# A new order of gates, ups, spreads and residues in an attention and mixture-of-experts block

## The chip, the cores and the metric

The kernel runs on the eight cores of one Trainium2 chip. Each core computes 512 of the 4096 tokens of the output (half of one of four sequences of 1024) and holds all weights itself; nothing passes between cores. The metric is the device time of the slowest core in microseconds (us).

## The reference

An attention layer and a mixture of experts, each followed by a residual and a layer norm. The model width is 128.

```python
Q, K, V = x @ W1 + b1, x @ W2 + b2, x @ W3 + b3
attn = softmax(Q @ K.T * 128 ** -0.5)
x = layernorm(x + attn @ V @ W4 + b4)
scores = sigmoid(x @ gate_w.T)                  # 64 experts
# of 8 groups the 4 best by the sum of their two best scores + bias;
# of those the 8 best experts; weights scores / their sum * 2.5
for each expert e:
    y += w[:, e] * ((silu(x @ We_gate[e]) * (x @ We_up[e])) @ We_down[e])
y += (silu(x @ Ws_gate) * (x @ Ws_up)) @ Ws_down  # shared expert
out = layernorm(x + y)
```

All 64 experts are computed for all tokens, with a weight of zero where an expert is not chosen. An expert's inner width is 64.

## The kernel before

The tokens of a core stay turned, features on the 128 partitions and 512 tokens along a row. Two experts of inner width 64 make a *pair* of width 128: q = 1 to 32; q = 0 is the shared expert. Two pairs make a *group* of weights, g = 0 to 15, 384 KB, one transfer.

Every large product runs in three matmuls (`split3`, L230 to L234): each operand is a rounded part `hi` and its residue `lo`, and hi x hi, lo x hi and hi x lo are added in PSUM. ScalarE makes a group's hi (`split_group`), GpSimd its residue w_lo (`rest_of_group`, L854).

For a pair the steps are:

- `gate(q)` and `up(q)` on TensorE, into a PSUM bank each, 512 columns in fp32. `silu(q)` on ScalarE reads the gate's bank.
- The routing weight of each expert must multiply each of its 64 rows. For q = 1 to 4 TensorE makes this with a matmul (`spread(q)`, L633) and VectorE multiplies. From q = 5 on it comes by two broadcast transfers per pair from a scratch in device memory (`load_spread`, L377) into eight slots of w_spread.
- For two pairs of three GpSimd multiplies silu by the spread weight (`weigh(q)`, L901) and VectorE then by up (`hidden(q)`); for the third VectorE does both (`gate(q)` of VectorE, L1147, then `hidden(q)`).
- `split_hidden(q)` on ScalarE and `rest_of_hidden(q)` on VectorE (L1166) make the hi and lo of the hidden values. I call the latter rest(q).
- `down(q)` on TensorE adds the pair's output into bank 6. Sums of all pairs stay there.

Each engine runs its instructions in the order in which the program lists them, and waits on semaphores. A bank is written anew only when its last reader is done; which bank a gate or an up has (the tables EARLY_GATE, GATE, LATE_GATE, KEPT_UP, LATE_UP, SPREAD) so says for whom it waits (`gate_bank_free`, `up_bank_free`). TensorE first does gates 1 to 12 with ups 1 to 4 while VectorE works out the routing (a chain of small instructions that ends in w_full, L1102), turns the weights (`turn_weights`), and then, after a stretch written out by hand with the spreads and the first downs, runs the loop from q = 9: up(q), gate(q + 8), down(q - 4). An up(q) of the loop waits for rest(q - 4), whose bank it takes.

Ahead of that stand the attention and the first norm. Their last part, in two halves of 256 tokens, is a chain through all engines: residual and statistics on VectorE, a root on GpSimd, x1 on VectorE, `turn_x1` on TensorE, hi on ScalarE, lo on VectorE, `logits` on TensorE. Filler matmuls on zeros (`turn_idle`, L409) keep TensorE busy in it.

The transfers of weights and spreads are issued by SyncE in one list: groups 0 to 11 at the start, then the routing rows to the scratch, then the spreads 5 to 32, with groups 12 to 15 behind the spreads named in LOADS_BEHIND. A late group's load waits until its slot's pairs have been through down. REST_BEHIND names behind which pair's weigh GpSimd makes the residues of groups 9 to 15, `split_after` behind which silu ScalarE makes their hi.

At the end the last pair is done in halves, its down product goes straight to turned tiles of 128 tokens (`last_down`), the sum of all others is added by a matmul with the identity (`turn_sum`), and the last norm follows tile by tile.

## Time and profile before

| | |
|---|---|
| time, median of 3 runs (lowest, highest) | 113.77 us (113.33, 114.11) |
| profiled execution | 113.93 us |
| its spans, cores 0 to 7 | 111.3, 112.2, 111.9, 110.2, 110.5, 110.4, 110.9, 110.0 us |
| TensorE busy, of a span of 112.2 us | 103.8 us (93%), 515 matmuls |
| VectorE, ScalarE, GpSimd busy | 84.5, 73.2, 67.6 us |
| moved by DMA | 15.25 MB |

The profile shows the slowest core, here core 1. PE is TensorE's matmuls, PEld its weight loads, DVE VectorE, ACT ScalarE, POOL GpSimd, SP SyncE; q behind a name is its queue. In a row of the timeline stand start and duration in us, the engine, the line, the operation, out<-in by the program's names and the shape; a bracket gives idle time before it and who ended it. The ends of matmuls are modelled, and consecutive ones overlap in the rows.

### The profile page before, as it was taken

To read this page: it belongs to the slowest core of one execution; us is meant where nothing else is said; L and a number is where in the kernel's file an instruction comes from. 1 tells how busy PE (TensorE), PEld (TensorE's weight loads), DVE (VectorE), ACT (ScalarE), POOL (GpSimd) and SP (SyncE) were. 2 spreads that over 40 slices of the span, in tenths; PEclk is the share of its full clock that TensorE was granted. 3 is DMA by queue.
4 is the path that set the end of the run, shared out by engine and by line. 5 is a ranking of instruction groups with operands and counts; after the bars stand their busy time and mean duration, and the time that the engine had idled before them with its cause. 6 is when DMAs were issued, how large, how long until landed. Compare 5 with 4: busy or idle time off the path is not lost.

```text
span 112.2 us, 1722 instructions; the slowest of 8 cores (110.0 to 112.2 us)
## 1 busy us (share of the span) xinstructions
PE 103.8 (93%) x515; PEld 82.7 (74%) x515; DVE 84.5 (75%) x228; ACT 73.2 (65%) x132; POOL 67.6 (60%) x53
## 2 busy tenths in 40 slices
PE   5999999999989999999889999999888999999950
PEld 2797889995767876568568888888657888888840
DVE  1366998963979888896689697879483787999671
ACT  5257999995219996987486798666743462445631
POOL 0044990099940063997947979969799998800000
...
GB/s 89 167 267 289 291 331 342 305 5 3 3 0 0 6 0 0 47 50 205 201 173 241 239 259 233 231 229 232 276 155 150 131 44 149 3 0 0 0 0 94
DMA packets 7737, 15.25 MB, mean 136 GB/s; under 512 B 1264, under 2 KB 1648, under 8 KB 7728
## 3 DMA queue, kind: packets, MB, share of 16 engines
...
HBM read 14.75 MB, written 0.39 MB: 135 GB/s over the span
## 4 chain that ended last, share of the span: by engine, by line
PE 50%; DMA 15%; SPq 11%; POOL 11%; DVE 4%; issue 4%; ACT 3%; POOLq 0%; DVEq 0%
DMA w_spread<-w_scratch 13%; PE ps L232 12%; PE ps L234 11%; PE ps L233 11%; SPq L377 10%; POOL w_lo L854 5%; POOL act_g L901 4%; PE ps L471 3%; PE ps L409 2%; PE ps L481 2%; DMA w_scratch<-w_rows 2%; PE ps L402 2%; POOL rstd L858 1%; ACT L779 1%; SPq L371 1%
## 5 line engine op out<-in xcount | busy, mean ns | idle before, releaser
L901 POOL TENSOR_TENSOR act_g<-act_g,w_spread 128x512 f32<-128x512 f32 x20 | 25.6, 1299 | 5.8 <-DMA w_spread<-w_scratch 5.8
L687 ACT ACTIVATE hid_hi<-ps 128x512 fp32r<-128x512 f32 (+2 forms) x36 | 20.8, 585 | 11.8 <-DVE ps L1157 5.3
L854 POOL TENSOR_TENSOR w_lo<-w_raw,shared_room 128x768 fp32r<-128x768 f32 x12 | 22.2, 1847 | 8.5 <-DVE masked L1077 8.0
L234 PE MATMUL ps<-x1T_hi,w_lo 128*128 128x512 f32 (+1 forms) x69 | 26.1, 378 | 0.0
L779 ACT ACTIVATE act_g<-ps 128x512 f32<-128x512 f32 x28 | 16.6, 599 | 9.3 <-PE ps L234 8.7
L1166 DVE TENSOR_TENSOR hid_lo<-ps,hid_hi 128x512 fp32r<-128x512 f32 x31 | 21.0, 683 | 2.1 <-ACT hid_hi L687 2.0
L232 PE MATMUL ps<-x1T_hi,shared_room 128*128 128x512 f32 (+1 forms) x49 | 19.5, 398 | 1.3 <-POOL w_lo L854 0.9
L233 PE MATMUL ps<-x1T_lo,shared_room 128*128 128x512 f32 (+1 forms) x49 | 19.1, 390 | 0.0
L1157 DVE TENSOR_TENSOR ps<-act_g,ps 128x512 f32<-128x512 f32 x19 | 13.1, 692 | 5.8 <-PE ps L234 3.7
L234 PEld LDWEIGHTS ps<-x1T_hi,w_lo 128*128 128x128 f32 x69 | 12.9, 188 | 2.6
L232 PEld LDWEIGHTS ps<-x1T_hi,shared_room 128*128 128x128 f32 x49 | 9.2, 188 | 4.9 <-POOL w_lo L854 1.8
L234 PE MATMUL ps<-hid_hi,w_lo 128*128 128x512 f32 x31 | 12.2, 394 | 0.0
L854 POOL TENSOR_TENSOR w_lo<-w_raw,w_hi 128x768 fp32r<-128x768 f32 x4 | 7.3, 1839 | 5.8 <-ACT w_hi L687 5.8
L233 PEld LDWEIGHTS ps<-x1T_lo,shared_room 128*128 128x128 f32 x49 | 9.2, 189 | 2.0
L687 ACT ACTIVATE shared_room<-w_raw 128x768 fp32r<-128x768 f32 x12 | 10.0, 847 | 0.8 <-DMA w_raw<-w_pairs 0.8
L232 PE MATMUL ps<-hid_hi,shared_room 128*128 128x512 f32 x23 | 9.1, 394 | 0.0
L233 PE MATMUL ps<-hid_lo,shared_room 128*128 128x512 f32 x23 | 9.0, 392 | 0.0
L232 PE MATMUL ps<-x1T_hi,w_hi 128*128 128x512 f32 (+1 forms) x20 | 7.3, 364 | 0.2 <-ACT gated L687 0.2
L854 POOL TENSOR_TENSOR shared_room<-x_tok,shared_room 128x512 fp32r<-128x512 f32 x2 | 2.6, 1282 | 8.1 <-ACT shared_room L687 8.1
L1147 DVE TENSOR_TENSOR ps<-act_g,ps 128x512 f32<-128x512 f32 x8 | 5.5, 691 | 2.3 <-PE ps L234 2.2
L233 PE MATMUL ps<-x1T_lo,w_hi 128*128 128x512 f32 (+1 forms) x20 | 7.0, 349 | 0.0
L234 PEld LDWEIGHTS ps<-hid_hi,w_lo 128*128 128x128 f32 x31 | 5.8, 188 | 1.3
...
## 6 DMA issues: line engine op xcount, KB each, us to landing
...
```

The source lines that it names most:

```text
L232: nc.tensor.matmul(to, lhs[0], rhs[0], start=start, stop=False)
L233: nc.tensor.matmul(to, lhs[0], rhs[1], start=False, stop=False)
L234: return nc.tensor.matmul(to, lhs[1], rhs[0], start=False, stop=stop)
L377: sp.dma_start(w_spread[k * F:(k + 1) * F, spread_slot(q), :], w_scratch[2 * (q - 1) + k:2 * (q - 1) + k + 1, :].to_broadcast([F, HALF])). ...
L471: mm = nc.tensor.transpose(cols(TURN[j] + h, t), probs[:, j, k * P:(k + 1) * P], ident)
L687: return nc.scalar.activation(to, of, ACT.Copy, **more)
L779: nc.scalar.activation(silu_of(q), ps[:, gate_bank(q), :], ACT.Silu).then_inc(sem["silu_sb"], 1)
L854: return nc.gpsimd.tensor_tensor(to, a, hi.bitcast(F32), ALU.subtract)
L901: nc.gpsimd.tensor_tensor(silu_of(q), silu_of(q), w_spread[:, spread_slot(q), :], ALU.mult).then_inc(sem["weighted_sb"], 1)
L1147: v.tensor_tensor(hidden_of(q), silu_of(q), hidden_of(q), ALU.mult).then_inc(sem["late_gated_sb"], 1)
L1157: v.tensor_tensor(hidden_of(q), silu_of(q), hidden_of(q), ALU.mult).then_inc(sem["hid_sb"], 1)
L1166: v.tensor_tensor(to, hidden_of(q), hid_hi[units(q), hid_slot(q), :].bitcast(F32), ALU.subtract).then_inc(sem["hid_lo_sb"], 1)
```

## The change

It has these parts:

- TensorE: two of four fillers before turn_x1(1) give way to the first half of gate(3); banks of gates, ups and spreads are dealt anew; gate(13) comes before spread(1), up(7) before gate(14), spread(4) before down(2). The shared expert's lo product of down reads 128 rows instead of 64; the added rows of its weights are zeros.
- VectorE: the first norm's statistics tile by tile; the residues of the first hidden values in another order, rest(5) directly behind rest(4).
- ScalarE: silu(12) before the copy of the turned weights; hidden values 1 to 3 split around silu(13) and group 8; group 12 split one step sooner.
- SyncE and GpSimd: groups 12, 14 and 15 loaded one or two spreads sooner; residues of groups 9 and 11 to 15 made one to three pairs sooner.
- The tail on TensorE: three tiles of the last down before the first sum.

TensorE at the turning of the second half of x1, before the change (L409 the fillers, L510 turn_x1, L232 to L234 gate(2) of the first half):

```order
L409 MATMUL ps<-act_g 128x512 x4
L510 MATMUL ps<-first,x 128x128 [waits x1T_lo_sb,x1_sb]
L510 MATMUL ps<-first,x 128x128
L232 MATMUL ps<-x1T_hi,w_hi 128x256 [waits w_lo_sb]
L233 MATMUL ps<-x1T_lo,w_hi 128x256
L234 MATMUL ps<-x1T_hi,w_lo 128x256
```

and after it (L415 the fillers, L516 turn_x1):

```order
L415 MATMUL ps<-act_g 128x512 x2
L232 MATMUL ps<-x1T_hi,w_hi 128x256 [waits w_lo_sb]
L233 MATMUL ps<-x1T_lo,w_hi 128x256
L234 MATMUL ps<-x1T_hi,w_lo 128x256
L516 MATMUL ps<-first,x 128x128 [waits x1T_lo_sb,x1_sb]
L516 MATMUL ps<-first,x 128x128
L232 MATMUL ps<-x1T_hi,w_hi 128x256 [waits w_lo_sb]
L233 MATMUL ps<-x1T_lo,w_hi 128x256
L234 MATMUL ps<-x1T_hi,w_lo 128x256
```

Two fillers have gone, and three half matmuls of gate(3) stand before the transposes.

TensorE around the first spreads, before, from up(6) on (L633 the spreads, L605 and L606 the shared expert's down, last row the start of gate(13)):

```order
L232 MATMUL ps<-x1T_hi,w_hi 128x512 [waits up_sb]
L233 MATMUL ps<-x1T_lo,w_hi 128x512
L234 MATMUL ps<-x1T_hi,w_lo 128x512
L633 MATMUL ps<-wT,chooser 128x512 [waits wT_hi_sb,wT_lo_sb,silu_sb,chooser_sb]
L633 MATMUL ps<-wT,chooser 128x512 [waits rows_sb]
L605 MATMUL ps<-hid_hi,shared_hi 128x512 [waits shared_down_sb,hid_lo_sb]
L606 MATMUL ps<-hid_hi,shared_lo 128x512
L633 MATMUL ps<-wT,chooser 128x512 [waits hid_lo_sb]
L232 MATMUL ps<-x1T_hi,shared_room 128x512 [waits silu_sb,w_lo_sb]
```

and after (L637 the spreads, L609 and L610 the shared expert's down):

```order
L232 MATMUL ps<-x1T_hi,w_hi 128x512 [waits up_sb]
L233 MATMUL ps<-x1T_lo,w_hi 128x512
L234 MATMUL ps<-x1T_hi,w_lo 128x512
L232 MATMUL ps<-x1T_hi,shared_room 128x512 [waits silu_sb,w_lo_sb]
L233 MATMUL ps<-x1T_lo,shared_room 128x512
L234 MATMUL ps<-x1T_hi,w_lo 128x512
L637 MATMUL ps<-wT,chooser 128x512 [waits wT_hi_sb,wT_lo_sb,rows_sb,chooser_sb]
L637 MATMUL ps<-wT,chooser 128x512 [waits silu_sb]
L609 MATMUL ps<-hid_hi,shared_hi 128x512 [waits shared_down_sb,hid_lo_sb]
L610 MATMUL ps<-hid_hi,shared_lo 128x512
L637 MATMUL ps<-wT,chooser 128x512 [waits hid_lo_sb]
```

gate(13) has moved in front of spread(1), which now waits for the copy of the routing rows (rows_sb), and no longer for a silu.

GpSimd from weigh(6) on, before (L901 weigh, L854 a group's residue, groups 9 and 10):

```order
L901 TENSOR_TENSOR act_g<-act_g,w_spread 128x512 [waits spread_in1,silu_sb]
L901 TENSOR_TENSOR act_g<-act_g,w_spread 128x512 [waits spread_in2,silu_sb]
L901 TENSOR_TENSOR act_g<-act_g,w_spread 128x512 [waits spread_in4,silu_sb]
L854 TENSOR_TENSOR w_lo<-w_raw,shared_room 128x768 [waits w_hi_sb]
L901 TENSOR_TENSOR act_g<-act_g,w_spread 128x512 [waits spread_in5,silu_sb]
L854 TENSOR_TENSOR w_lo<-w_raw,shared_room 128x768 [waits w_hi_sb]
L901 TENSOR_TENSOR act_g<-act_g,w_spread 128x512 [waits spread_in7,silu_sb]
```

and after (L912 weigh, L865 residues of groups 9, 10 and 11):

```order
L912 TENSOR_TENSOR act_g<-act_g,w_spread 128x512 [waits spread_in1,silu_sb]
L912 TENSOR_TENSOR act_g<-act_g,w_spread 128x512 [waits spread_in2,silu_sb]
L865 TENSOR_TENSOR w_lo<-w_raw,shared_room 128x768 [waits w_hi_sb]
L912 TENSOR_TENSOR act_g<-act_g,w_spread 128x512 [waits spread_in4,silu_sb]
L912 TENSOR_TENSOR act_g<-act_g,w_spread 128x512 [waits spread_in5,silu_sb]
L865 TENSOR_TENSOR w_lo<-w_raw,shared_room 128x768 [waits w_hi_sb]
L912 TENSOR_TENSOR act_g<-act_g,w_spread 128x512 [waits spread_in7,silu_sb]
L865 TENSOR_TENSOR w_lo<-w_raw,shared_room 128x768 [waits w_hi_sb]
```

The residue of group 9 now stands before weigh(9), and that of group 11 behind weigh(12).

```diff
--- before.py
+++ after.py
@@ -39,8 +39,8 @@
 
 LEAD = 8
 LAG = 4
-LOADS_BEHIND = (9, 12, 17, 20)
-REST_BEHIND = (9, 10, 13, 16, 19, 22, 24)
+LOADS_BEHIND = (8, 12, 16, 18)
+REST_BEHIND = (7, 10, 12, 13, 16, 19, 22)
 
 
 def late(q):
@@ -182,15 +182,15 @@
         X1_TURN = 6
         LOGITS = 7
         SHARED = 5
-        EARLY_GATE = (0, 2, 4)
-        GATE = (0, 2)
-        LATE_GATE = (7, 2, 0)
-        KEPT_UP = (1, 3)
-        SPREAD = (4, 7, 5, 7)
-        LATE_UP = (3, 1, 4, 5)
+        EARLY_GATE = (0, 2, 6)
+        MIDDLE_GATE = (4, 0, 2)
+        LATE_GATE = (7, 4, 0)
+        KEPT_UP = (1, 3, 7, 1)
+        SPREAD = (7, 4, 5, 7)
+        LATE_UP = (3, 1, 2, 5)
         WT_BANK = 7
         SUM = 6
-        LAST_UP = (5, 2)
+        LAST_UP = (5, 4)
         Y_TURN = (0, 7, 1, 3)
 
         sem = {}
@@ -317,26 +317,32 @@
             return sem["w_lo_sb"], g + 1
 
         def gate_bank(q):
-            if q < 12:
-                return EARLY_GATE[(q - 1) % 3]
-            return GATE[q % 2] if q < 17 else LATE_GATE[(q - 17) % 3]
+            if q < 4:
+                return EARLY_GATE[q - 1]
+            if q < 13:
+                return MIDDLE_GATE[(q - 4) % 3]
+            return {13: 0, 14: 0, 15: 4, 16: 0}[q] if q < 17 else LATE_GATE[(q - 17) % 3]
 
         def gate_bank_free(q):
 
-            if q == 17:
-                return rest_done(4)
-            return sem["silu_sb"], q - (2 if 11 < q < 17 else 3)
+            if q in (15, 17):
+                return rest_done({15: 2, 17: 4}[q])
+            return sem["silu_sb"], {5: 1, 6: 2, 13: 11, 14: 13, 16: 14}.get(q, q - 3)
 
         def up_bank(q):
             if late(q):
                 return LATE_UP[(q - KEPT - 1) % 4]
-            return KEPT_UP[(q - 1) % 2]
+            return KEPT_UP[q - 1]
 
         def up_bank_free(q):
 
+            if q == 3:
+                return sem["exp_sb"], 2
             if q < 7:
-                return sem["up_sb"], {3: 1, 4: 2, 5: 4, 6: 3}[q]
-            return rest_done({7: 1, 8: 3}.get(q, q - 4))
+                return sem["up_sb"], {4: 1, 5: 2, 6: 4}[q]
+            if q == 7:
+                return sem["silu_sb"], 12
+            return rest_done({8: 3}.get(q, q - 4))
 
         def spread_bank(q):
 
@@ -539,11 +545,11 @@
             project(1)
             mix_two(0, range(1, TPH))
             mix_two(1)
-            turn_idle(2, GATE[0])
+            turn_idle(2, EARLY_GATE[0])
             turn_x1(0)
             project(2)
             project(3)
-            turn_idle(1, GATE[0])
+            turn_idle(1, EARLY_GATE[0])
             logits(0)
 
             def halves(to, lhs, rhs, c, stop=True):
@@ -562,7 +568,7 @@
 
             def gate(q, c=None):
                 pe.wait_ge(*split_done(group_of(q)[0]))
-                if q > 3:
+                if q > 4:
                     pe.wait_ge(*gate_bank_free(q))
                 mm = halves(ps[:, gate_bank(q), :], split_pair(q, slice(0, P)), (x1T_hi[:, :], x1T_lo[:, :]), c)
                 if c != 0:
@@ -579,23 +585,21 @@
 
                 for c in range(2):
                     if c:
-                        pe.wait_ge(sem["silu_sb"], 30)
+                        pe.wait_ge(sem["silu_sb"], LAST - 2)
                     else:
                         pe.wait_ge(*up_bank_free(LAST))
                     x1s = (part(x1T_hi, c), part(x1T_lo, c))
                     split3(part(ps[:, LAST_UP[c], :], c), split_pair(LAST, slice(P, 2 * P)), x1s).then_inc(sem["up_ps"], 1)
 
-            def last_down(c):
+            def last_down(j):
                 hi, lo = (m[:, hid_slot(LAST), :] for m in (hid_hi, hid_lo))
-                pe.wait_ge(sem["hid_lo_sb"], LAST + c + 1)
-                for j in range(2 * c, 2 * c + 2):
-                    split3(cols(Y_TURN[j], 0), (tile(hi, j), tile(lo, j)), split_pair(LAST, slice(2 * P, W)), start=True, stop=False)
-
-            def turn_sum(c):
-
-                pe.wait_ge(sem["yT_sb"], c + 1)
-                for j in range(2 * c, 2 * c + 2):
-                    nc.tensor.matmul(cols(Y_TURN[j], 0), tile(yT, j), ident, start=False, stop=True).then_inc(sem["yt_ps"], 1)
+                pe.wait_ge(sem["hid_lo_sb"], LAST + j // 2 + 1)
+                split3(cols(Y_TURN[j], 0), (tile(hi, j), tile(lo, j)), split_pair(LAST, slice(2 * P, W)), start=True, stop=False)
+
+            def turn_sum(j):
+
+                pe.wait_ge(sem["yT_sb"], j // 2 + 1)
+                nc.tensor.matmul(cols(Y_TURN[j], 0), tile(yT, j), ident, start=False, stop=True).then_inc(sem["yt_ps"], 1)
 
             def shared_down():
 
@@ -603,7 +607,7 @@
                 pe.wait_ge(sem["shared_down_sb"], 1)
                 both = hid_hi[:, hid_slot(0), :]
                 nc.tensor.matmul(ps[:, SUM, :], shared_hi[:, P:2 * P], both, start=True, stop=False)
-                nc.tensor.matmul(ps[:, SUM, :], shared_lo[units(0), P:2 * P], both[units(0), :], start=False, stop=False).then_inc(sem["dn_ps"], 1)
+                nc.tensor.matmul(ps[:, SUM, :], shared_lo[:, P:2 * P], both, start=False, stop=False).then_inc(sem["dn_ps"], 1)
 
             def down(q):
                 pe.wait_ge(*rest_done(q))
@@ -623,20 +627,21 @@
 
                 if q == 1:
                     pe.wait_ge(sem["chooser_sb"], 1)
-                    pe.wait_ge(sem["silu_sb"], 9)
+                    pe.wait_ge(sem["rows_sb"], 1)
                     pe.wait_ge(sem["wT_hi_sb"], 1)
                     pe.wait_ge(sem["wT_lo_sb"], 1)
                 elif q == 2:
-                    pe.wait_ge(sem["rows_sb"], 1)
+                    pe.wait_ge(sem["silu_sb"], 10)
                 else:
-                    pe.wait_ge(*rest_done({3: 0, 4: 2}[q]))
+                    pe.wait_ge(*rest_done({3: 0, 4: 1}[q]))
                 nc.tensor.matmul(hidden_of(q), choose(q), wT[:, :], start=True, stop=True).then_inc(sem["spread_ps"], 1)
 
 
             shared_gate_up(0)
             gate(1, 0)
             up(1, 0)
-            turn_idle(4, X1_TURN)
+            turn_idle(2, EARLY_GATE[1])
+            gate(3, 0)
             turn_x1(1)
             gate(2, 0)
             up(2, 0)
@@ -645,24 +650,25 @@
             for q in range(1, HALVED):
                 gate(q, 1)
                 up(q, 1)
-            for q in range(HALVED, KEPT + 1):
-                gate(q)
-                up(q)
+            gate(3, 1)
+            up(3)
+            gate(4)
+            up(4)
             for q in range(KEPT + 1, TURNED_AT):
                 gate(q)
             turn_weights()
             up(5)
             up(6)
+            gate(13)
             spread(1)
             spread(2)
             shared_down()
             spread(3)
-            gate(13)
+            up(7)
             gate(14)
             down(1)
-            up(7)
+            spread(4)
             down(2)
-            spread(4)
             gate(15)
             down(3)
             up(8)
@@ -676,9 +682,13 @@
             last_up()
             for q in range(LAST - LAG, LAST):
                 down(q)
-            for c in range(2):
-                last_down(c)
-                turn_sum(c)
+            for j in range(3):
+                last_down(j)
+            for j in range(2):
+                turn_sum(j)
+            last_down(3)
+            for j in range(2, 4):
+                turn_sum(j)
 
 
         @block.scalar
@@ -802,15 +812,16 @@
             copy_up(4)
             for q in range(5, 12):
                 silu(q)
+            silu(12)
             act.wait_ge(sem["wT_ps"], 1)
             copy(wT[0:E, :], ps[0:E, WT_BANK, :]).then_inc(sem["wT_hi_sb"], 1)
             split_hidden(0)
-            silu(12)
             split_group(7)
-            for q in range(1, 4):
-                split_hidden(q)
             silu(13)
+            split_hidden(1)
+            split_hidden(2)
             split_group(8)
+            split_hidden(3)
             silu(14)
             split_group(9)
             silu(15)
@@ -993,12 +1004,13 @@
                 ve.wait_ge(sem["res_sb"], j + 1)
                 v.bn_stats(bn[:, j, :], x_res(j)).then_inc(sem["bn_sb"], 1)
 
-            def moments(h):
+            def moments(j):
+                ve.wait_ge(sem["bn_sb"], j + 1)
+                hold(ve)
+                v.bn_aggr(mv[:, j, :], bn[:, j, :]).then_inc(sem["mv_sb"], 1)
+
+            def variances(h):
                 two = slice(2 * h, 2 * h + 2)
-                for j in range(2 * h, 2 * h + 2):
-                    ve.wait_ge(sem["bn_sb"], j + 1)
-                    hold(ve)
-                    v.bn_aggr(mv[:, j, :], bn[:, j, :]).then_inc(sem["mv_sb"], 1)
                 ve.wait_ge(sem["mv_sb"], 2 * h + 2)
                 v.tensor_scalar(var_eps[:, two], mv[:, two, 1], EPS, None, ALU.add).then_inc(sem["ve_sb"], 1)
 
@@ -1114,9 +1126,11 @@
             inverse(0)
             residual(0)
             stats(0)
+            moments(0)
             residual(1)
             stats(1)
-            moments(0)
+            moments(1)
+            variances(0)
             inverse(1)
             normalise(0)
             turned_x1_lo(0)
@@ -1124,7 +1138,9 @@
             residual(3)
             stats(2)
             stats(3)
-            moments(1)
+            moments(2)
+            moments(3)
+            variances(1)
             one_more(0)
             sigmoid(slice(0, 1))
             normalise(1)
@@ -1183,15 +1199,17 @@
             rest_of_hidden(0)
             hidden(1)
             hidden(2)
+            rest_of_hidden(1)
             hidden(3)
-            rest_of_hidden(1)
             rest_of_hidden(2)
+            gate(5)
             rest_of_hidden(3)
-            gate(5)
             hidden(4)
+            hidden(5)
             rest_of_hidden(4)
-            hidden(5)
-            for q in range(6, LAST):
+            rest_of_hidden(5)
+            hidden(6)
+            for q in range(7, LAST):
                 if not weighted_on_pool(q):
                     gate(q)
                 hidden(q)
@@ -1255,7 +1273,7 @@
 
 def split_after(g):
 
-    return {11: 9, 12: 11, 13: 13, 14: 16, 15: 18}[g]
+    return {11: 9, 12: 10, 13: 13, 14: 16, 15: 18}[g]
 
 
 # ---- launch: eight cores; the host only lays the data out ----
```

## Rows read from the trace of the kernel before

**Rows 1.** The list of cores: span and mean granted clock of each.

```profile
core 1: 112.2 us, clock 1.000
core 2: 111.9 us, clock 0.989
core 6: 110.9 us, clock 0.992
```

**Rows 2.** Busy us (x) of PE, PEld, DVE, ACT, POOL; clock, DMA share, GB/s; core 1.

```profile
60.00:65.00 5.00, 5.00 (x24) 4.00 (x23) 3.86 (x8) 4.11 (x8) 4.25 (x4) 1.00 1.01 231
```

**Rows 3.** Timeline of TensorE, core 1: start, duration, line, operation, tiles, count.

```profile
30.12 1.04 PE L409 MATMUL ps<-act_g 128*128 128x512 bf16 x4
31.27 0.44 PE L510 MATMUL ps<-first,x 128*128 128x128 f32 x2
36.26 0.50 PE L232 MATMUL ps<-x1T_hi,w_hi 128*128 128x512 f32 x1 [0.23 <-ACT gated L687]
38.47 0.40 PE L232 MATMUL ps<-x1T_hi,w_hi 128*128 128x512 f32 x1
43.64 0.47 PE L232 MATMUL ps<-x1T_hi,shared_room 128*128 128x512 f32 x1
44.77 0.48 PE L232 MATMUL ps<-x1T_hi,w_hi 128*128 128x512 f32 x1
46.62 0.70 PE L633 MATMUL ps<-wT,chooser 128*128 128x512 f32 x2 [0.21 <-DVE wT L1182]
47.67 0.49 PE L606 MATMUL ps<-hid_hi,shared_lo 64*128 64x512 f32 x1
48.44 0.39 PE L232 MATMUL ps<-x1T_hi,shared_room 128*128 128x512 f32 x1
```

**Rows 4.** Timeline of ScalarE, core 1: silu(4), then silu(5) to silu(11).

```profile
38.81 0.60 ACT L779 ACTIVATE gated<-ps 128x512 f32<-128x512 f32 x1
39.78 4.42 ACT L779 ACTIVATE act_g<-ps 128x512 f32<-128x512 f32 x7
```

**Rows 5.** Timeline of VectorE, core 1, with what ended an idle time.

```profile
43.06 0.88 DVE L1102 TENSOR_SCALAR w_full<-w_raw,w_inv 128x128 f32<-128x128 f32 x4
45.78 0.69 DVE L1182 TENSOR_TENSOR wT<-ps,wT 64x512 fp32r<-64x512 f32 x1
46.50 0.69 DVE L1166 TENSOR_TENSOR hid_hi<-ps,hid_hi 64x512 fp32r<-64x512 f32 x1
47.23 1.29 DVE L1153 TENSOR_TENSOR ps<-gated,ps 128x512 f32<-128x512 f32 x2
54.49 0.69 DVE L1166 TENSOR_TENSOR hid_lo<-ps,hid_hi 128x512 fp32r<-128x512 f32 x1 [1.04 <-ACT hid_hi L687]
```

**Rows 6.** Timeline of TensorE, core 1: down(4) and up(9).

```profile
55.24 0.50 PE L232 MATMUL ps<-hid_hi,w_hi 128*128 128x512 f32 x1 [0.50 <-DVE hid_lo L1166]
57.20 0.50 PE L232 MATMUL ps<-x1T_hi,shared_room 128*128 128x512 f32 x1 [0.31 <-DVE hid_lo L1166]
```

**Rows 7.** Timeline of GpSimd, core 1: weigh(9) and weigh(10).

```profile
57.70 1.30 POOL L901 TENSOR_TENSOR act_g<-act_g,w_spread 128x512 f32<-128x512 f32 x1 [1.69 <-DMA w_spread<-w_scratch]
61.55 1.31 POOL L901 TENSOR_TENSOR act_g<-act_g,w_spread 128x512 f32<-128x512 f32 x1 [0.75 <-DMA w_spread<-w_scratch]
```

**Rows 8.** Timeline of SyncE's DMA queue, core 1: spreads, then group 12.

```profile
48.10 6.08 SPq L377 DMA_DIRECT2D w_spread<-w_scratch  x10
54.23 0.57 SPq L371 DMA_DIRECT2D w_raw<-w_pairs  x1
```

**Rows 9.** The view of tile w_spread: its transfers, core 1.

```profile
DMA to landing us min/median/max: 3.1/5.4/8.5
```

**Rows 10.** Who waited for whom, TensorE, 33 to 112 us, core 1.

```profile
PE ps L232 <- POOL w_lo L854: 0.9, 2, 0.6
```

**Rows 11.** Timeline of TensorE on core 2: gate(29).

```profile
84.01 0.50 PE L232 MATMUL ps<-x1T_hi,shared_room 128*128 128x512 f32 x1 [0.37 <-POOL w_lo L854]
```

**Rows 12.** Timeline of TensorE, core 1: the first sums of the tail.

```profile
106.19 0.71 PE L598 MATMUL ps<-first,gated 128*128 128x128 f32 x4
```

## The prediction

> **What bounds the kernel now.** I read the list of cores first. The slowest core, 1, spans 112.2 us, core 2 spans 111.9 and core 6 only 110.9, all at nearly full clock [rows 1]. The profiled execution took 113.93 us, 1.73 more than its slowest span; the median of the runs is 113.77, so the two stand within 0.2. Then the busy shares: TensorE is busy 5.00 of 5.00 us between 60 and 65 us, while the DMA engines' share is 1.01 at 231 GB/s [rows 2]. So TensorE is the bound, DMA is full beside it, and only time in which TensorE stands still, or does filler, can be won. The third view is the timeline of TensorE. A matmul of 512 columns follows the one before by 0.233 us: up(3), gate(4) and up(4) take 2.21 us from 36.26 to 38.47, nine matmuls with the first late by a tenth [rows 3]. What a bracket names as idle is shorter than the loss, since it counts from the modelled end; I take losses from start to start.
>
> **First stretch, up to the weights' turn.** (a) Before turn_x1(1) stand four filler matmuls, 30.12 to 31.05, and the transposes start at 31.27 [rows 3], when x1 is there. Now two fillers and half of gate(3) (three matmuls of 256 columns, 0.35) end at 30.94, still before 31.27: free, and gate(3) is 0.35 shorter later. (b) up(3) stood until 36.26 for ScalarE's copy of up(1) [rows 3]. In bank 7 it needs only the exp of the logits, long done. That is 0.50 with the slow first matmul. gate(5) then starts at 37.62, not 38.47 [rows 3]. (c) Something takes a place there: gate(7) now uses bank 4 after gate(4), and ScalarE's chain of silus is not moved. silu(4) runs from 38.81 for 0.60, silu(5) from 39.78 [rows 4]. So gate(7), which could start at 39.0, starts at 39.5, and gate(8) at 40.5 instead of 40.3: 0.6 lost with the slow first matmuls. (d) gate(12) waits for silu(9) instead of silu(10); 0.24 of the start at 43.64 [rows 3] goes. It ends at 44.05, not 44.42. The routing weights are there at 43.94 (43.06 plus 0.88) [rows 5], so the transposes can start. Of 0.85 won, 0.37 is left. Had I taken (c) for nothing, it would be 0.9; had every gate of 7 to 12 to wait for ScalarE, zero.
>
> The statistics of VectorE are cut into single steps, aggregation 0 before residual 1. It is the same number of instructions on a chain that TensorE waits for; one aggregation is some 0.2 us. I take nothing, with 0.1 either way.
>
> **Second stretch, spreads.** up(5) starts at 44.40 instead of 44.77 [rows 3]. gate(13) now stands before spread(1). spread(1) started at 46.62, when wT_lo (45.78 plus 0.69) was there [rows 3, 5]; now wT_lo is there at about 46.2, TensorE comes at 46.58, with gate(13) done: 0.70 of work that no longer follows. The 64-row matmul at 47.67 is followed 0.8 later by gate(13) at 48.44 [rows 3], for two matmuls; over 128 rows that is 0.5, so about 0.3 less. After spread(3) TensorE stands at 47.8, against 48.44 plus 0.70: 1.35 ahead.
>
> This isn't kept whole, for the residuals' chain on VectorE is the next to be late. It ran 0.69 per step and 0.60 from step to step when nothing waits (46.50, 47.23) [rows 5]. Now rest(0) starts at 46.2 and hidden(1) at 47.05, when spread(1) is out. hidden(1), hidden(2), rest(1), hidden(3), rest(2), gate(5), rest(3) are seven steps of 0.60 with one wait of 0.25 for ScalarE: hidden(4) at 51.5, done at 52.2. ScalarE has silu(15) before its copy, which then runs from 52.7 to 53.3, and rest(4) from 53.35 to 54.05, against 54.49 plus 0.69 [rows 5]. down(4) starts at 54.1 instead of 55.24 [rows 6]: 1.1 ahead. Here the gain of the 64-row matmul is hidden: without it TensorE still reaches down(4) before 54.1. Then up(9) stood until 57.20 for rest(5) [rows 6]. In the new order rest(5) follows rest(4) at once, done at 54.7, and up(9) starts at 55.55. So the loop begins **1.65 us** sooner. Bounds: 1.1 if rest(5) is as late as before beside rest(4), 2.1 if silu(15) isn't in the way.
>
> **The loop: transfers.** SyncE issues the spreads from 48.10, ten in 6.08 us, and group 12 at 54.23, behind spread 9 [rows 8]. Now the routing rows are 0.37 sooner, and group 12 stands before spread 9. GpSimd's weigh(9) started at 57.70 and weigh(10) at 61.55, both waiting for their spread, with group 12 between them: 3.85 us apart [rows 7]. So spread 9 will be late. Lowest: 57.65 less 0.37, plus 384 KB at 231 GB/s (1.7) [rows 2]: 59.0. Highest: plus the whole 3.85: 61.1. I take 59.4, nearer to the low end, since spread 10's own bytes are in the 3.85. weigh(9) takes 1.3, hidden(9) 0.65, and rest(8) behind it on VectorE 0.75, so rest(8) is done at 62.1. up(12) needs it, and would come at 55.55 + 3 x 2.10 = 61.85: **0.3 lost**, 1.35 left.
>
> The Trainium skill's page "DMA: Bandwidth & Descriptors" (section "Queues, rings and completion order") says that each DMA engine takes the descriptors of its ring in order, though a later one may finish first. By that, the spread is late by the group's bytes alone: the low end, with no loss at up(12).
>
> Is the loop kept fed? GpSimd does group 9 after weigh(7), in the time in which it stood, and 11 to 15 one to three weighs sooner; the sum of its work is the same. With 1.85 for a residue and 1.3 for a weigh, weigh(13) ends at 68.5 and rest(12) at 69.8; up(16) wants it at 70.6. Group 13 is done at 74.6 for gate(27) at 77.6, group 14 at 80.5 for gate(29) at 81.8. TensorE's two waits for w_lo on core 1 are 0.9 idle in all [rows 10] and, with 0.16 each that the modelled ends hide, **1.25** from start to start; they go. Core 2 has one, 0.37 idle [rows 11], some **0.5**. Moved loads of groups 14 and 15 put spreads 17, 19 and 20 back by 1.7; these have over 4 us until their up.
>
> **Tail.** last_down(2) fills the wait before the sums at 106.19 [rows 12], 0.13; with the statistics behind it I take **0.1**.
>
> **Sum.** Core 1: 112.2 - 1.35 - 1.25 - 0.1 = 109.5. Core 2: 111.9 - 1.35 - 0.5 - 0.1 = 109.95, now the slowest; core 6, with no such wait, 109.5. With 1.73 around it 111.7, against the median's footing 111.5: I say **111.6 us**.
>
> **Rivals.**
> 1. No loss at up(12): spread 9 lands at 59.0. For it speaks that DMA's rate is known; against, that no spread landed so soon behind a group. Core 2 ends at 109.65, time 111.3. The Trainium skill's ring order gives the same. Chance 0.20.
> 2. Spread 9 is late by the whole 3.85. rest(8) is done at 63.8, up(12) starts at 63.85, 0.35 later than before (57.20 + 3 x 2.10 = 63.5). The front's gain is gone and the residues' gain left: core 1 111.2, time 112.9. Chance 0.13.
> 3. Slower than before: spread 9 takes as long as the slowest spread of the trace, 8.5 us from issue [rows 9]. Issued at 53.85 it lands at 62.35 and up(12) starts at 65.1, 1.6 later than before. Core 2: 111.9 + 1.6 - 0.5 - 0.1 = 112.9, time 114.6. It decides from a landing at 61.65 on, where up(12) starts 0.9 late and core 2 ends at core 1's old 112.2. Against it: that 8.5 belongs to a time with a longer queue. Chance 0.05.
>
> **Numbers.** The forecast has 0.62. Its own range is 111.1 to 112.1 (the 2.1 and the 1.1 of the front, the 0.1 of the statistics). The range for 8 in 10 takes in rival 1 with the front's upper bound, 110.8, and most of rival 2, 112.9. What this kernel's measurement can tell is about 1%: faster means under 112.6. The forecast and rival 1 lie there, and a little of rival 2: 0.84. Within 1%: the rest of rival 2 and most of rival 3, 0.13. Slower 0.03.
>
> **What would show it.** up(3) without a wait, and gates 7 and 8 waiting for silus on TensorE's timeline; gate(5) 0.85 sooner. gate(13) directly before the first spread, and down(4) still waiting for VectorE's rest, at about 54.1. up(9) at 55.6 (times of core 1, if x1 comes as now). weigh(9) waiting for its spread until 59 to 60, and a small wait at up(12). No wait for w_lo from 75 us on. TensorE's busy time is lower by two fillers. I am wrong if up(12) or up(16) stands for over 1 us, if the gates from 9 on wait for ScalarE too, or if the logits of the second half come later than before.

## The result, and the profile after

The changed kernel took **112.44 us** (median of 4 runs, 112.20 to 112.68) against 113.94 (113.33 to 114.60) for the kernel before in the same comparison: a ratio of **0.985, 95% interval 0.981 to 0.990**, so 1.5 us faster. The time lies in the forecast's range of 110.8 to 112.9, but 0.8 above the 111.6 that I named. The profiled execution took 112.68 us, 1.78 more than its slowest span.

The page of the changed kernel, with the busy time of each engine, and then its list of cores, which answers to [rows 1]:

```profile
span 110.9 us, 1723 instructions; the slowest of 8 cores (108.9 to 110.9 us)
PE 100.2 (90%) x516; PEld 80.6 (73%) x516; DVE 83.8 (76%) x228; ACT 72.2 (65%) x132; POOL 67.3 (61%) x53
```

```profile
core 0: 109.1 us, clock 1.000
core 3: 110.2 us, clock 0.995
core 4: 110.9 us, clock 0.995
core 5: 108.9 us, clock 0.991
```

The slowest core is now 4, and the cores lie 2.0 apart: something delays some of them and not others. In the other three executions the slowest is core 5, core 2 beside 3, and core 3, at 110.4 to 110.7, so it is not tied to one core. I read core 5 first, the fastest, where nothing does. The clock does not set them apart (0.991 on the fastest, 0.995 on the slowest). To compare cores, I count from the first matmul of the second half's logits, since cores reach it at 31.9 to 33.6. On core 5 that is 32.70, on core 1 of the kernel before 32.64, so 0.06 is to be added to the prediction's times. TensorE's timeline on core 5, up to the spreads:

```profile
30.19 0.60 PE L415 MATMUL ps<-act_g 128*128 128x512 bf16 x2
31.33 0.44 PE L516 MATMUL ps<-first,x 128*128 128x128 f32 x2 [0.19 <-DVE x L1020]
37.73 0.39 PE L232 MATMUL ps<-x1T_hi,w_hi 128*128 128x512 f32 x1
39.60 0.47 PE L232 MATMUL ps<-x1T_hi,w_hi 128*128 128x512 f32 x1 [0.30 <-ACT gated L789]
40.59 0.47 PE L232 MATMUL ps<-x1T_hi,w_hi 128*128 128x512 f32 x1
44.52 0.48 PE L232 MATMUL ps<-x1T_hi,w_hi 128*128 128x512 f32 x1
46.00 0.39 PE L232 MATMUL ps<-x1T_hi,shared_room 128*128 128x512 f32 x1
46.69 0.62 PE L637 MATMUL ps<-wT,chooser 128*128 128x512 f32 x2
47.39 0.40 PE L610 MATMUL ps<-hid_hi,shared_lo 128*128 128x512 f32 x1
47.63 0.39 PE L637 MATMUL ps<-wT,chooser 128*128 128x512 f32 x1
47.86 0.39 PE L232 MATMUL ps<-x1T_hi,w_hi 128*128 128x512 f32 x1
54.06 0.50 PE L232 MATMUL ps<-hid_hi,w_hi 128*128 128x512 f32 x1 [0.50 <-DVE hid_lo L1182]
```

Two fillers stand before the transposes at 31.33. gate(5) starts at 37.73 (forecast 37.62 and the 0.06), gate(7) at 39.60 after a wait for silu(4), gate(8) at 40.59 for silu(5) (forecast 39.5 and 40.5), up(5) at 44.52 (44.40). gate(13), at 46.00, stands ahead of spread(1) at 46.69 (46.58), and up(7), behind spread(3), starts at 47.86. Then the stream meets the one wait that is left: down(4) at 54.06 for rest(4) (forecast 54.1). The same stretch on VectorE and ScalarE:

```profile
45.52 0.69 DVE L1198 TENSOR_TENSOR wT<-ps,wT 64x512 fp32r<-64x512 f32 x1
47.20 1.29 DVE L1169 TENSOR_TENSOR ps<-gated,ps 128x512 f32<-128x512 f32 x2 [0.26 <-PE ps L637]
53.31 1.29 DVE L1182 TENSOR_TENSOR hid_lo<-ps,hid_hi 128x512 fp32r<-128x512 f32 x2 [0.47 <-ACT hid_hi L697]
```

```profile
52.69 1.08 ACT L697 ACTIVATE hid_hi<-ps 128x512 fp32r<-128x512 f32 x2
```

wT is done at 46.21, the chain of seven steps begins at 47.20, ScalarE's copy comes at 52.69 and rest(4) at 53.31 (forecast 52.7 and 53.35), and rest(5) follows it in the same row, which had no room for one before [rows 5]. Relative to the logits up(9), the start of the loop, comes at 22.86 instead of 24.57: **1.70 sooner, where 1.65 was forecast**. down(5), the third step of the loop, starts at 24.26 instead of 26.07 on every core, 1.81 sooner: up(9) no longer waits, and the slow first matmul behind its wait (0.1) has gone too. I use down(5) as the mark below.

Then core 4, which ends last. GpSimd, VectorE and TensorE from the ninth spread on:

```profile
56.41 1.85 POOL L865 TENSOR_TENSOR w_lo<-w_raw,shared_room 128x768 fp32r<-128x768 f32 x1
61.03 2.52 POOL L912 TENSOR_TENSOR act_g<-act_g,w_spread 128x512 f32<-128x512 f32 x2 [2.77 <-DMA w_spread<-w_scratch]
```

```profile
62.43 0.70 DVE L1173 TENSOR_TENSOR ps<-act_g,ps 128x512 f32<-128x512 f32 x1 [2.34 <-POOL act_g L912]
63.04 0.68 DVE L1182 TENSOR_TENSOR hid_lo<-ps,hid_hi 128x512 fp32r<-128x512 f32 x1
```

```profile
63.78 0.50 PE L232 MATMUL ps<-x1T_hi,shared_room 128*128 128x512 f32 x1 [1.26 <-DVE hid_lo L1182]
```

Read upward it is one chain: up(12) stands 1.26 for rest(8), rest(8) comes behind hidden(9), hidden(9) waits for weigh(9), and weigh(9) waits 2.77 for its spread. From start to start it costs 1.5. Before, weigh(9) came at 57.70 [rows 7]. Core 3 shows a second wait, at up(10):

```profile
55.01 2.54 POOL L912 TENSOR_TENSOR act_g<-act_g,w_spread 128x512 f32<-128x512 f32 x2 [2.24 <-DMA w_spread<-w_scratch]
```

```profile
59.00 0.50 PE L232 MATMUL ps<-x1T_hi,shared_room 128*128 128x512 f32 x1 [1.18 <-DVE hid_lo L1182]
```

Here it is weigh(6) that waits, for spread 6. The whole chip, worked out from the trace of each core: landings after the logits' matmul, and what the turns with up(10) and up(12) take over 2.10.

| core | spread 6 | spread 9 | lost at up(10) | lost at up(12) | end |
|---|---|---|---|---|---|
| 0 | 19.71 | 26.00 | 0.05 | 0.00 | 76.10 |
| 1 | 21.86 | 27.21 | 1.14 | 0.00 | 77.27 |
| 2 | 21.51 | 27.55 | 0.76 | 0.64 | 77.47 |
| 3 | 22.17 | 26.79 | 1.42 | 0.00 | 77.52 |
| 4 | 20.69 | 27.81 | 0.07 | 1.51 | 77.81 |
| 5 | 19.76 | 26.05 | 0.05 | 0.00 | 76.16 |
| 6 | 20.16 | 27.20 | 0.08 | 0.97 | 77.14 |
| 7 | 20.46 | 26.75 | 0.09 | 0.48 | 76.66 |

Before, spread 6 landed at 20.2 to 20.7 and spread 9 at 24.3 to 25.8, neither wait stood on any core, cores 3 to 7 ended at 78.05 to 78.19, and cores 0 to 2, with waits for w_lo, at 79.41, 79.51 and 78.87. No wait for w_lo is left on any core. So undisturbed cores gained 1.95, and the core that ends last 79.51 - 77.81 = 1.7. Of this 0.45 does not show in the spans (112.2 to 110.9), as core 4 comes to the logits at 33.09, core 1 before at 32.64; other kernels with the same first part come at 31.9 to 33.2, so I take it for scatter and not for a doing of the change.

### The profile page after: what moved, and what is told of

It is laid out like the page before. It is cut to its first block, busy times and chain, and to the rows that moved or that the text cites. A ratio compares the mean times of both kernels' runs of the same rounds, so it can differ in the third digit from the quotient of the medians.

```text
span 110.9 us, 1723 instructions; the slowest of 8 cores (108.9 to 110.9 us)
## 1 busy us (share of the span) xinstructions
PE 100.2 (90%) x516; PEld 80.6 (73%) x516; DVE 83.8 (76%) x228; ACT 72.2 (65%) x132; POOL 67.3 (61%) x53
## 4 chain that ended last, share of the span: by engine, by line
PE 56%; DMA 14%; ACT 9%; DVE 7%; POOL 6%; SPq 3%; issue 2%; DVEq 0%; POOLq 0%
PE ps L232 17%; PE ps L234 16%; PE ps L233 16%; DMA w_raw<-w_pairs 8%; DMA w_spread<-w_scratch 6%; POOL w_lo L865 3%; PE ps L487 2%; ACT gated L735 2%; ACT gated L789 2%; PE ps L477 2%; ACT gated L697 1%; POOL rstd L869 1%; POOL act_g L912 1%; ACT L789 1%; DVE gated L981 1%
## 5 line engine op out<-in xcount | busy, mean ns | idle before, releaser
L912 POOL TENSOR_TENSOR act_g<-act_g,w_spread 128x512 f32<-128x512 f32 x20 | 25.5, 1304 | 4.6 <-DMA w_spread<-w_scratch 4.6
L865 POOL TENSOR_TENSOR w_lo<-w_raw,shared_room 128x768 fp32r<-128x768 f32 x12 | 22.1, 1850 | 8.0 <-DVE masked L1089 8.0
L234 PE MATMUL ps<-x1T_hi,w_lo 128*128 128x512 f32 (+1 forms) x70 | 26.2, 375 | 0.0
L232 PE MATMUL ps<-x1T_hi,shared_room 128*128 128x512 f32 (+1 forms) x49 | 19.4, 396 | 1.3 <-DVE hid_lo L1182 1.3
L234 PEld LDWEIGHTS ps<-x1T_hi,w_lo 128*128 128x128 f32 x70 | 13.1, 188 | 2.6
L232 PEld LDWEIGHTS ps<-x1T_hi,shared_room 128*128 128x128 f32 x49 | 9.2, 188 | 4.1 <-DVE hid_lo L1182 2.2
L234 PE MATMUL ps<-hid_hi,w_lo 128*128 128x512 f32 x31 | 12.2, 393 | 0.0
L865 POOL TENSOR_TENSOR w_lo<-w_raw,w_hi 128x768 fp32r<-128x768 f32 x4 | 7.3, 1836 | 7.4 <-ACT w_hi L697 7.4
L232 PE MATMUL ps<-hid_hi,shared_room 128*128 128x512 f32 x23 | 9.1, 394 | 0.0
L232 PE MATMUL ps<-x1T_hi,w_hi 128*128 128x512 f32 (+1 forms) x21 | 7.7, 365 | 0.4 <-ACT gated L789 0.4
L865 POOL TENSOR_TENSOR shared_room<-x_tok,shared_room 128x512 fp32r<-128x512 f32 x2 | 2.6, 1278 | 7.1 <-ACT shared_room L697 7.1
L234 PEld LDWEIGHTS ps<-hid_hi,w_lo 128*128 128x128 f32 x31 | 5.8, 188 | 1.3
```

The lines of the kernel that those rows point to most:

```text
L232: nc.tensor.matmul(to, lhs[0], rhs[0], start=start, stop=False)
L234: return nc.tensor.matmul(to, lhs[1], rhs[0], start=False, stop=stop)
L865: return nc.gpsimd.tensor_tensor(to, a, hi.bitcast(F32), ALU.subtract)
L912: nc.gpsimd.tensor_tensor(silu_of(q), silu_of(q), w_spread[:, spread_slot(q), :], ALU.mult).then_inc(sem["weighted_sb"], 1)
```

## The experiments

The theory after the result: three parts act apart, the front (1.8 sooner on every core), the residues (the waits for w_lo), and group 12's load ahead of spread 9, which gives back up to 1.5 on the worst core. The rivals: the front's gain is the 128-row matmul; the residues gain nothing by themselves; the late spreads come from TensorE being ahead, whatever the load.

The first four ran on one chip at nearly full clock, beside the kernel before at 113.67. The changed kernel was not among them; what they are set against of it is the trace above and the ratios.

**E1, the front without the new loads and residues.** From the changed kernel:

```diff
-LOADS_BEHIND = (8, 12, 16, 18)
-REST_BEHIND = (7, 10, 12, 13, 16, 19, 22)
+LOADS_BEHIND = (9, 12, 17, 20)
+REST_BEHIND = (9, 10, 13, 16, 19, 22, 24)
-    return {11: 9, 12: 10, 13: 13, 14: 16, 15: 18}[g]
+    return {11: 9, 12: 11, 13: 13, 14: 16, 15: 18}[g]
```

> The changed kernel with the three lists of late weight groups (loads, residues on GpSimd, hi parts on ScalarE) as before; everything else of the change stays. Theory A (the gain is made before the loop, a part of it is lost again because group 12 is loaded ahead of spread 9): down(5) comes 1.8 us sooner after the second logits than before, as in the changed kernel; up(12) doesn't wait, since spread 9 lands as before; but groups 13 and 14 are late for their gates on most cores now, since TensorE is 1.8 us ahead and the residues are not: stalls of 1 to 2 us near 78 to 84 us. Time 112.5 to 113.3. Rival B (the residues' lists carry most of the gain and the front's gain is lost in the loop whatever they are): 113.5 or more.

Measured: 112.99 us, ratio 0.993 (0.990 to 0.996). down(5) is at 24.26 again, and spread 9 lands at 23.8 to 25.2, so up(12) never stands. But now every core ends behind an undisturbed one, by 0.5 to 1.9. Six of the eight stand idle for w_lo, cores 3, 6 and 7 among them, which did not before; cores 4 and 5 (0.5 and 0.9 behind) show hardly an idle time. The view of who waited for whom, TensorE, core 1, and its timeline on core 6:

```profile
PE ps L232 <- POOL w_lo L865: 1.0, 3, 0.5
```

```profile
61.18 0.50 PE L232 MATMUL ps<-x1T_hi,shared_room 128*128 128x512 f32 x1 [0.20 <-POOL w_lo L865]
70.45 0.50 PE L232 MATMUL ps<-x1T_hi,shared_room 128*128 128x512 f32 x1 [0.65 <-POOL w_lo L865]
```

These are gate(19) and gate(23); on other cores it is gate(27) or gate(29). I had expected waits of 1 to 2 us at the last two alone, and they are 0.2 to 0.65 each, from gate(19) on. The cores end at 76.65 to 78.02, against the undisturbed 76.1. A TensorE that is 1.8 ahead meets the residues, which GpSimd makes no sooner. The front alone is thus worth 0.7 of its 1.8 on the chip's time.

**E2, the new loads and residues in the kernel before** (the same three lines, the other way round).

> The kernel before with only the three lists of late weight groups as in the change. Theory A: the waits for w_lo at gates 27 and 29 go (0 to 1.25 us, by core), spread 9 lands later but TensorE is later too, so up(12) waits 0.3 at most: 113.0 to 113.5, no more than 0.8 us of the 1.5. Rival B: 112.4 to 112.8, most of the gain.

Measured: 113.03 us, 0.995 (0.993 to 0.998). The waits for w_lo are gone on all cores, which end at 78.06 to 78.24, within 0.2 of each other. Spread 9 lands at 26.5 to 28.1, as late as in the changed kernel; the timeline of GpSimd, core 1:

```profile
59.94 2.54 POOL L901 TENSOR_TENSOR act_g<-act_g,w_spread 128x512 f32<-128x512 f32 x2 [1.69 <-DMA w_spread<-w_scratch]
```

Yet it costs only 0.05 on core 5, 0.15 on core 4 and nothing on the others at up(12), since TensorE comes there 1.8 later. So the late spread comes from the order of the transfers and not from the faster front, and the front only turns it into a wait: the third rival falls.

**E3, group 12's load behind spread 9 again.**

```diff
-LOADS_BEHIND = (8, 12, 16, 18)
+LOADS_BEHIND = (9, 12, 16, 18)
```

> The changed kernel with the load of group 12 issued behind spread 9 as before, instead of ahead of it. Theory A (that load delays spread 9, and so up(12)): weigh(9) starts 1.5 to 2 us sooner, the wait at up(12), 0 to 1.4 us on the eight cores, is gone, and the slowest core is 0.5 to 0.8 us faster: 111.7 to 112.0. Rival C (the spreads are late because TensorE comes sooner to transfers that start at nearly the same time, whatever their order): weigh(10) and so up(13) wait instead, time within 0.3 of the changed kernel's 112.4.

Measured: **111.49 us**, 0.981 (0.976 to 0.986). SyncE's queue on core 4, here and then in the changed kernel:

```profile
47.75 6.22 SPq L383 DMA_DIRECT2D w_spread<-w_scratch  x10
54.02 0.58 SPq L377 DMA_DIRECT2D w_raw<-w_pairs  x1
```

```profile
48.21 4.93 SPq L383 DMA_DIRECT2D w_spread<-w_scratch  x8
53.19 0.58 SPq L377 DMA_DIRECT2D w_raw<-w_pairs  x1
53.82 4.92 SPq L383 DMA_DIRECT2D w_spread<-w_scratch  x8
```

and GpSimd on core 4 of E3:

```profile
57.63 1.29 POOL L912 TENSOR_TENSOR act_g<-act_g,w_spread 128x512 f32<-128x512 f32 x1 [0.29 <-DMA w_spread<-w_scratch]
60.44 1.29 POOL L912 TENSOR_TENSOR act_g<-act_g,w_spread 128x512 f32<-128x512 f32 x1 [1.51 <-DMA w_spread<-w_scratch]
```

weigh(9) starts at 57.63, not 61.03. Spread 9 lands at 23.7 to 25.9 on the eight cores (mean 24.8, against 26.9 in the changed kernel), up(12) waits on none, and six cores end at 76.1 to 76.4. No residue is missed. So this load ahead of spread 9 is what is paid at up(12). Spread 10 lands at 27.9 in the mean here and at 28.0 in the changed kernel: the order chooses which of the two spreads comes late, and the wait of 1.51 for spread 10 costs TensorE nothing. The time is 0.2 below what I expected. Cores 2 and 3 end at 77.4 to 77.6, with the wait at up(10), 1.5 and 1.2, where spread 6 lands at 22.25 and 21.91. Spread 6 is issued before group 12 in both orders, so its lateness is another thing.

**E4, the shared down's lo matmul over 64 rows again.**

```diff
-nc.tensor.matmul(ps[:, SUM, :], shared_lo[:, P:2 * P], both, ...
+nc.tensor.matmul(ps[:, SUM, :], shared_lo[units(0), P:2 * P], both[units(0), :], ...
```

> The changed kernel with the shared expert's lo product of down over 64 rows as before. The forecast said that its gain (0.3 us) is hidden, since down(4) waits for VectorE's rest(4) anyhow: the gaps of 0.2 around the 64-row matmul are back, down(1) starts up to 0.3 later, down(4) at the same time after the second logits, and the time is within 0.15 of the changed kernel's. If instead spread(3), which stands behind the 64-row matmul, feeds the chain that down(4) waits for, down(4) and the time are 0.2 to 0.4 us later.

Measured: 112.10 us, 0.986 (0.982 to 0.991), as the changed kernel's 0.985. TensorE, core 6:

```profile
46.48 0.40 PE L609 MATMUL ps<-hid_hi,shared_hi 128*128 128x512 f32 x1
46.81 0.49 PE L610 MATMUL ps<-hid_hi,shared_lo 64*128 64x512 f32 x1
47.23 0.50 PE L637 MATMUL ps<-wT,chooser 128*128 128x512 f32 x1
53.39 0.50 PE L232 MATMUL ps<-hid_hi,w_hi 128*128 128x512 f32 x1 [0.51 <-DVE hid_lo L1182]
```

The matmul costs 0.33 and 0.42 on its two sides, 0.75 in all, where two matmuls of 128 rows take 0.47; in the changed kernel it is 47.16 to 47.63. down(1) comes 0.32 later (16.92 for 16.60), down(4) at the same 21.36 on every core. The 0.3 is real and hidden behind VectorE's rest(4), as forecast. The Trainium skill, page "TensorEngine Tiling (Array Packing)", section "Key Properties", says that a change of the tiling mode drains TensorE; the two wide steps around the row with 64*128 agree.

The next eight ran on two other chips, E5 to E8 on one and E9 to E12 on the other. The granted clock there was 0.82 to 0.84 on all cores of every profiled execution, and the kernel before took 122.70 and 122.72 us; the rows of the page for TensorE's busy time and its clock, of the changed kernel:

```profile
PE   6489999999999999999899999999999999999960
PEclk9976988888888888888888888888888888888885
```

TensorE is busy for 60% and 40% of the first two slices. The clock dips in the third and fourth slice, is back in the fifth, and reads 0.8 from the sixth on, between the two levels of 1.2 and 2.4 GHz and nearer the upper, while TensorE is 80% busy or more up to the last two slices. A matmul of 512 columns then follows the one before by 0.262 us, a turn takes 2.36 instead of 2.10, and the other engines keep their pace. Each ratio is to the kernel before on the same chip. The times that I expected for E5 to E8 and E10 to E12 are for full clock, so only their mechanisms are tested here.

**E9, the changed kernel there.**

> The changed kernel itself, beside the three others of this call, so that they stand against it on one chip. If TensorE is granted its full clock: 112.1 to 112.6, waits of 0 to 1.5 us at up(10) or up(12) by core. At the lower clock of the last four runs (0.83): 120.5 to 121.0 and hardly a wait in the loop, since TensorE then comes later to the same transfers.

Measured: 120.93 us, 0.985 (0.981 to 0.989). The ratio is the same, but no up(12) stands: spread 9 lands at 26.6 to 27.8 as before, and up(12) comes later. All cores end at 83.99 to 84.20.

**E5 and E11, groups 12 and 13 two spreads later still.**

```diff
-LOADS_BEHIND = (8, 12, 16, 18)
+LOADS_BEHIND = (11, 14, 17, 20)
-    return {11: 9, 12: 10, 13: 13, 14: 16, 15: 18}[g]
+    return {11: 9, 12: 13, 13: 15, 14: 18, 15: 20}[g]
```

> The changed kernel with groups 12 to 15 loaded behind spreads 11, 14, 17 and 20, and their hi parts made behind the silus of steps 13, 15, 18 and 20 of the loop, so that each still lands before its gate; GpSimd's residues stay where the change put them. Theory A (spreads 9 and 10 are the ones that TensorE waits for, and a group ahead of them costs): no wait at up(12), as with only group 12 moved back, and the wait at up(10) stays where spread 6 is late by itself: 111.3 to 111.8. If the loads now come too late, gates 25 to 31 wait for their residues and the time is 112 or more. Rival C (order of loads doesn't matter): as the changed kernel, 112.1 to 112.5.

> Groups 12 to 15 loaded behind spreads 11, 14, 17 and 20, once more. At full clock, by theory A: no wait at up(12), waits at up(10) only where spread 6 is late by itself, 0.6 to 1.0 faster than the changed kernel beside it: 111.3 to 111.8.

Measured: 120.35 us, 0.981 (0.979 to 0.983), and 120.50, 0.982 (0.979 to 0.984). Spread 9 lands at 24.3 to 25.9, and the ends are 83.98 to 84.40, as in E9: at this clock there was no loss at up(12) to win back. Spread 6 landed at 22.4 and 22.8 on cores 6 and 7 with both loads far behind it, so group 12's place does not make that one late. On time alone E5 and E11 are a little below E9 (0.981 and 0.982 against 0.985), but the intervals overlap, and counted from the logits their cores end no sooner (83.98 at the least, against 83.99): no gain is shown.

**E6 and E10, E3 with gate(16) ahead of down(4)**, where TensorE stood for rest(4); E8 and E12 the same on E5.

```diff
             up(8)
-            down(4)
             gate(16)
+            down(4)
```

> The kernel with group 12 loaded behind spread 9, and on TensorE gate(16) ahead of down(4) instead of behind it. down(4) stands idle 0.66 us from start to start for VectorE's rest(4); gate(16) needs nothing of that. If TensorE's order decides: down(4) without a wait, down(5) 0.65 sooner after the second logits (23.6 instead of 24.26), slowest core 0.3 to 0.6 faster than its base: 110.9 to 111.3. If the residuals' chain on VectorE or the spreads decide, up(9) or up(10) waits instead and the time is within 0.2 of the base's 111.5.

> Group 12 loaded behind spread 9 and gate(16) ahead of down(4), once more. At full clock: down(4) without its wait, but the loop then starts 0.65 sooner against the same transfers, so that up(10) may wait where spread 6 or 7 lands late. 110.9 to 111.4 if that stays rare, 111.4 to 111.8 (as group 12 alone) if it is the rule.

> Both: loads of groups 12 to 15 behind spreads 11, 14, 17 and 20, and gate(16) ahead of down(4). If the two effects are separate, it is as fast as the faster of the two or 0.1 to 0.4 faster: 110.8 to 111.3. If the late loads make gates 25 to 31 wait once TensorE comes another 0.65 sooner, it is slower than with group 12 alone moved back.

> Both edits. At full clock the spreads up to 11 have no weight load among them, so that the 0.65 of gate(16) should be kept: 110.7 to 111.2, the fastest of the four. If spread 6's own lateness is what bounds, 111.2 to 111.6.

Measured: 119.88 us, 0.978 (0.976 to 0.980); 120.30, 0.979 (0.976 to 0.982); 120.01, 0.979 (0.976 to 0.981); 120.15, 0.978 (0.974 to 0.982). The one stall of the stream is gone. Neither the two chips nor the place of the loads makes a difference: E12, which I had expected to be the fastest of its four, ends as E10 does. TensorE's timeline in E9, core 0, then in E6, core 0, whose logits come 0.85 later; down(4) is the row at 56.27, and the one at 57.42, behind gate(16):

```profile
54.98 0.43 PE L232 MATMUL ps<-x1T_hi,w_hi 128*128 128x512 f32 x1
56.27 0.55 PE L232 MATMUL ps<-hid_hi,w_hi 128*128 128x512 f32 x1 [0.33 <-DVE hid_lo L1182]
57.17 0.43 PE L232 MATMUL ps<-x1T_hi,shared_room 128*128 128x512 f32 x1
```

```profile
55.84 0.43 PE L232 MATMUL ps<-x1T_hi,w_hi 128*128 128x512 f32 x1
56.63 0.43 PE L232 MATMUL ps<-x1T_hi,shared_room 128*128 128x512 f32 x1
57.42 0.43 PE L232 MATMUL ps<-hid_hi,w_hi 128*128 128x512 f32 x1
```

down(5) comes at 25.21 instead of 25.83, and the ends move by the same 0.6, to 83.35 to 83.62: none of it is given back. It was not timed at full clock, where the stall was 0.50 idle.

**E7, E3 with gate(13) behind spread(3) again.**

```diff
-            gate(13)
             spread(1)
             spread(2)
             shared_down()
             spread(3)
+            gate(13)
```

> The kernel with group 12 loaded behind spread 9, and gate(13) behind spread(3) as before the change, instead of ahead of spread(1). The forecast took the 0.70 of gate(13) ahead of the spreads for a gain that is hidden only in part. By the chain on VectorE: spread(1) may start once wT_lo is there, 0.3 to 0.4 sooner than with gate(13) ahead, and so hidden(1), rest(4) and down(4) come 0.1 to 0.4 sooner while TensorE's own work is the same: 0 to 0.3 faster. If TensorE's own sum decides, down(1) comes later by what it stood before spread(1), and the time is 0.2 to 0.4 slower.

Measured: 121.60 us, 0.991 (0.989 to 0.992), well slower than its neighbours, so the expectation fell. down(4) is at 23.71 instead of 22.56, down(5) at 26.98 instead of 25.83: 1.15 later than in E9. E3 itself did not run at this clock, but E5 and E9, with the loads in two other orders, both have down(4) at 22.56, so the difference is gate(13)'s. ScalarE on core 0 and VectorE behind it:

```profile
51.40 0.60 ACT L789 ACTIVATE act_g<-ps 128x512 f32<-128x512 f32 x1 [2.02 <-PE ps L234]
```

```profile
52.52 0.69 DVE L1182 TENSOR_TENSOR hid_lo<-ps,hid_hi 128x512 fp32r<-128x512 f32 x1 [1.72 <-ACT hid_hi L697]
```

and the row of E9 that answers to the first:

```profile
48.87 0.60 ACT L789 ACTIVATE act_g<-ps 128x512 f32<-128x512 f32 x1 [0.28 <-PE ps L234]
```

silu(13) stands ahead of the copies in ScalarE's order. With gate(13) late it waits 2.0 for it, the copies wait behind it, and VectorE waits 1.7 for the first copy. I had counted gate(13)'s new place as 0.70 of TensorE's work moved into a gap, and expected VectorE's chain to start sooner with the spreads sooner. It was also what let ScalarE run on. In the kernel before, silu(13) stood behind these copies, so that a late gate(13) held none of them up. E7 therefore shows that the two moves of the change belong together, and not that gate(13)'s place alone is worth 1.15.

## Why the prediction was right, and where it was not

**The front: right, slightly under.** The bank of up(3), the waits of gates 7 and 8, gate(13) ahead of the spreads and the end of the chain at rest(4) came within 0.2 of the times I worked out, and the 1.65 was 1.70 at up(9) and 1.81 at down(5). The 0.6 that (c) names is 0.8 by its own starts (gate(8) at 40.5, where three gates behind 37.62 make 39.72), as measured; the end of gate(12) was worked out from the start at 40.5 and does not hang on it. down(5) shows the same 24.26 in E1, E3 and E4. The 64-row term was real and hidden (E4). What I had not seen is that silu(13), now ahead of the copies, needs gate(13) early (E7).

**The statistics: right.** From project(0) to the second half's logits it takes 10.3 to 10.4 before and after.

**The residues: right in kind, too small.** I took 1.25 for core 1 and 0.5 for core 2; against undisturbed cores they had lost 1.4 and 0.8, and core 0, which I left out, 1.3. E2 shows the waits go. E1 shows more, which my sum did not say: without the new order a part of the front's gain turns into waits for w_lo, from gate(19) on and no longer at the late gates alone. Alone the two parts give 0.993 and 0.995, together 0.989 by their product. The changed kernel's 0.985 (0.981 to 0.990) does not stand clear of that, as it pays for the late spread. E3's 0.981 (0.976 to 0.986) lies below it, but the product has an interval of its own, so by time alone it is only likely that the two give more together than apart. The traces say it more clearly: the waits for w_lo stand on three cores in the kernel before, on at least six in E1 and on none in E3.

**The loss at up(12): the mis-sized term.** I took spread 9 at 59.4, that is 26.8 after the logits of core 1. The eight cores have 26.0 to 27.8, mean 26.9, so as a mean the landing was right within 0.2. The way from the landing to up(12), which I added up to 2.7, is 2.9, so that core 7, with the landing I had forecast (26.75), lost 0.48 and not 0.3. But the time is that of the slowest core, and the worst of eight lost 1.5. Counted from the logits, as core 4 comes to them 0.45 after core 1, its spread landed at 27.8, where my high end of 61.1 is 28.5, and its up(12) came at 30.7, between the forecast's 29.5 and rival 2's 31.2, nearer to rival 2. It is still 0.3 sooner than before, not 0.35 later as in that rival, so the front's gain was not all gone. Cores 0 and 5 (26.0) are rival 1's case, whose landing is 26.4. Rival 2's own sum is off: it takes core 1, but by the same terms core 2 ends at 111.9 + 0.35 - 0.5 - 0.1 = 111.65, a time of 113.4, outside the range whose upper end of 112.9 it was to give. By my own words I would be wrong if up(12) stood over 1 us, and on core 4 it did, for 1.26. The low end of 59.0 was met, or undercut by 0.3, on two cores of eight. The Trainium skill's page "DMA: Bandwidth & Descriptors" (section "Queues, rings and completion order") says that each engine takes the descriptors of a ring in order; the lateness by the bytes alone that I drew from it held on those two cores and not on the other six. A term like this needs the spread over the cores, and the trace of before had it: 24.3 to 25.8 for the very same transfer, of which I read core 1 alone.

**A wait that no case had.** up(10) cost 0.8 to 1.4 on cores 1 to 3, for spread 6, and in E3 on cores 2 and 3. The front had used up the slack there: the losses are the landing less 20.75 (22.17 and 1.42, 21.86 and 1.14, 21.51 and 0.76), and in the kernel before, with up(10) 1.8 later, nothing before 22.5 would have cost. Why it lands at 21.5 to 22.3 on some cores is open. It is not group 12's place (E3, E5), and the cores change from run to run: it lands after 21.3 on cores 1 to 3 here, on 2 and 3 in E3, on 0 in E2 and E4, on 2 and 5 to 7 in E5, on none in E1.

**The sum.** The forecast's slowest core was core 2 at 109.95; core 4 came at 110.9. Counted from the logits, I had 76.94 for it and got 77.81, 0.87 over: 1.4 too little for the late spread (1.68 behind an undisturbed core, against 0.3), less 0.16 of the front, 0.27 of core 2's w_lo and 0.1 of the tail, which gave 0.2 (7.40 to 7.20 from the last down of the loop) where I took 0.1. TensorE's busy time, which I had named as lower by two fillers (0.5), cannot show them: it is 101.7 to 103.9 over the cores before and 100.2 to 102.4 now.

**A better version.** E3, at 0.981, was the fastest at full clock: 111.49, against 112.10 for E4 beside it, which equals the changed kernel but for a hidden matmul. The intervals overlap (0.976 to 0.986, 0.982 to 0.991), so the times alone don't decide between them; that up(12) waits on no core does speak for it. At the lower clock E6 and E10, with gate(16) ahead of down(4), ended before the changed kernel by 0.6 us on every core, counted from the logits.
